# SyncE's first read issued ahead of the u stores, its reads interleaved, and twelve more identity products on TensorE per batch

## The chip, the cores and the metric

The kernel runs on one core of a Trainium2 chip. The metric is the device time of one launch in microseconds (us). Engines: PE is TensorE, DVE is VectorE, ACT is ScalarE, POOL is GpSimd and SP is SyncE, which here only issues DMA transfers.

## What is computed

For each of 64 images with a text of 128 tokens: 196 image tokens (16x16 patches) and 128 text tokens, 324 tokens of width 192, go through one selective-scan (Mamba) block and one feed-forward block. Cut to what matters:

```
h  = concat(patches(x) @ conv_w + pos, emb[rosa(x_txt)])          # 64 x 324 x 192
xz = layernorm(h) @ W_in;  xp, z = silu(xz[:384]), xz[384:]
dt = softplus(x_dbl[:48] @ W_dt + b_dt);  u = dt * xp             # 324 x 384
state = exp(dt * A) * state + u * B        # over tokens, 16 states for each of 384 channels
y  = (sum_n state * C + D * xp) * silu(z);  h = h + layernorm(layernorm(h) + y @ W_out)
h  = h + gelu(layernorm(h) @ W0 + b0) @ W1 + b1
```

## The kernel before, in words

**Stages.** One step of the kernel handles one batch (an image with its text), and 60 of the 64 batches run in a loop of two steps each (`Fori`). In a step s, the scan works on batch b, while the front part (patches, norm, first projections) prepares batch b+2, the `ahead` part prepares dt, u, B and C of batch b+1, and the `behind` part finishes b-1. Each engine has its own program, written out by hand: `for j in range(UNITS)` with 16 units per step, and at each j the pieces of work that stand there. Engines meet only through semaphores, so an engine that waits holds up all that stands behind it in its own program.

**One unit of the scan** (all tiles 128x972: 32 channel rows x 4 states, 3 blocks of channels, 324 tokens):
- POOL `drive` (line 539): dBx = u_rep * B. Four buffers. For the first unit of each of the four chunks it waits for `u_in[chunk]`, the landing of u_rep.
- ACT `decay` (line 638): three activations exp(dt_rep * A) into one of two `states` buffers in PSUM. It waits for `dt_in[chunk]` and for the product two units earlier.
- DVE `scan` (line 1018), then `weigh` (line 1028): the scan over tokens, and its product with C.
- PE `sums` (line 788): three products with `fold` into `y_ps`.

POOL runs three units ahead of DVE, so its unit 13 already starts the next batch: `drive(a, 0)`, which needs `u_in[0]`.

**The way of dt and u.** POOL ends dt (line 603, at j = 7) and u (line 608, at j = 8). Both lie in 128 channels per tile and must be spread over states. SP therefore stores them to DRAM in three pieces each (`blocks(...)`, outermost dimension 4, then 32), and reads them back in four chunks each, every row broadcast to four partitions (`all_states(...)`, 128 partitions, 486 KB). Line 428 stores dt, 433 stores u, 438 reads dt chunks 0 and 1, 443 reads u chunks 0 and 1, 446 to 452 read the rest. A read waits for the store of its piece and for the last use of its buffer. All of them go through SP's one queue.

**PE between the sums.** At j = 2 to 4 stand the logits D0, D1, D2 of dt and the projections Z0, Z1; at j = 12 and 13 the projections M0, M1, M2; at j = 13 also the product with w1 into `y_ps`. Their results go to two PSUM banks in turn (`work[0]`, `work[1]`), and `begin` waits until ACT or DVE has emptied the bank. `fill(bank, n)` issues n products of the identity with itself into a bank that is overwritten right after; each is two matmul records in the profile. Before the change it stands at j = 2 (6), 7 (5) and 8 (5). On ACT the logits are read by lines 681 and 682, Z and M by line 654, and line 727 ends ACT's part of softplus, which POOL's line 592 waits for.

Of the kernel before, what the change touches and what calls it, by code (L numbers as in the profile page):

```python
# [38 lines left out]
QUADS = 4  # L39
CHUNKS = 4  # L40
UNITS = CHUNKS * QUADS
# [54 lines left out]
def wait(eng, sem, value):  # L96
    if not (isinstance(value, int) and value <= 0):
        eng.wait_ge(sem, value)


def build(nc, img_d, txt_d, convw_d, convb_d, pos_d, posid_d, emb_d, win_d, wx_d, wdt_d, bdt_d, alog_d, dskip_d,
# [20 lines left out]
    dt_d = nc.dram_tensor("dt_blocks", (BLOCK, NE_BLOCKS, NTOK), F32).ap()  # L122
    u_d = nc.dram_tensor("u_blocks", (BLOCK, NE_BLOCKS, NTOK), F32).ap()
    bc_d = nc.dram_tensor("bc_rows", (2, STATES, QUADS * NTOK), F32).ap()

    with ExitStack() as ctx:
# [3 lines left out]
        def sem(name):  # L130
            return ctx.enter_context(nc.semaphore(name))
# [60 lines left out]
        def piece(first, n):  # L192
            return big[:, first * UNIT:(first + n) * UNIT]

        dt_rep = piece(0, CHUNKS).rearrange("p (c x) -> p c x", c=CHUNKS)
        u_rep = piece(CHUNKS, CHUNKS).rearrange("p (c x) -> p c x", c=CHUNKS)
# [34 lines left out]
        dt_saved = [sem(f"dt_saved{k}") for k in range(KD)]  # L231
        dt_in = [sem(f"dt_in{i}") for i in range(CHUNKS)]
        u_done = sem("u_done")
        u_saved = [sem(f"u_saved{k}") for k in range(KD)]
        u_in = [sem(f"u_in{i}") for i in range(CHUNKS)]
        dA_done = sem("dA_done")
        dBx_done = sem("dBx_done")
# [64 lines left out]
        def wait_alone(eng, sem, value):  # L302

            if isinstance(value, int):
                wait(eng, sem, value)
            else:
                value = eng.to_reg(value)
                eng.wait_ge(dve_prep, ALL_DVE)
                eng.wait_ge(sem, value)
# [38 lines left out]
        def _(sp):  # L348
# [26 lines left out]
            def blocks(x, k, t0):  # L375
                n = P // BLOCK
                return x[:, n * k:n * k + n, t0:NTOK].rearrange("d i t -> i d t")

            def rows_in(kind, par):
                return bcr[:, par, kind].rearrange("p q t -> p (q t)")  # L380
# [4 lines left out]
            def all_states(x, chunk):  # L385
                some = x[:, ROWS * chunk:ROWS * chunk + ROWS, :].rearrange("d e t -> d (e t)")
                return some[:, None, :].broadcast_to([BLOCK, STATES, UNIT])

            def wait_sp(sem, value):

                wait_alone(sp, sem, value)
                if not isinstance(value, int):
                    sp.wait_ge(dve_prep, ALL_DVE)

            def step(s, load=True):
                f, a, b, c, e = (s.batch.plus(k) for k in (2, 1, 0, -1, -2))
                if s.out:
                    wait_sp(g_drained, e.count(1, 1))
                    bank, uses = s.work(1)
                    wait_sp(drained[bank], uses + 1)  # L400
                    sp.dma_start(out_d[e.index(), 0:NPATCH, :].rearrange("(t p) c -> p t c", p=TP),
                                 obuf[0:TP, e.par, 0:2, :]).then_inc(out_stored[e.par], 16)
                    sp.dma_start(out_d[e.index(), NPATCH:NTOK, :], obuf[:, e.par, 2, :])\
                      .then_inc(out_stored[e.par], 16)
                if s.ahead:

                    bank, uses = s.work("X0")
                    wait_sp(drained[bank], uses + 1)
                    wait_sp(b_in[b.par], b.plus(2).pair_count(16))
                    wait_sp(c_in[b.par], b.plus(2).pair_count(16))  # L410
                    sp.dma_start(bc_d.rearrange("a n (q t) -> (a n q) t", t=NTOK), bc[:]).then_inc(bc_saved, 16)
                    wait_sp(bc_saved, a.count(16, 16))
                    wait_sp(prod_done, c.count(UNITS, UNITS))
                    sp.dma_start(rows_in(0, a.par), all_blocks(0)).then_inc(b_in[a.par], 16)
                    sp.dma_start(rows_in(1, a.par), all_blocks(1)).then_inc(c_in[a.par], 16)

                if s.front and load:
                    bank, uses = s.work("P0")
                    wait_sp(filled[bank], uses + 1)
                    sp.dma_start(img[:, f.par, 0:KT * NPATCH], img_d[f.plus(2).index()].rearrange("p k t -> p (k t)"))\  # L420
                      .then_inc(img_in[f.par], 16)
                if s.ahead:

                    for chunk in range(CHUNKS):
                        wait_sp(dt_in[chunk], b.count(16, 16))
                    wait_sp(dt_done, a.count(1, 1))
                    for k in range(KD):
                        sp.dma_start(blocks(dt_d, k, 1), dt[:, k, 1:NTOK]).then_inc(dt_saved[k], 16)
                    for chunk in range(CHUNKS):
                        wait_sp(u_in[chunk], b.count(16, 16))  # L430
                    wait_sp(u_done, a.count(1, 1))
                    for k in range(KD):
                        sp.dma_start(blocks(u_d, k, 0), u[:, k, :]).then_inc(u_saved[k], 16)
                    for chunk in range(2):

                        wait_sp(dt_saved[chunk], a.count(16, 16))
                        wait_sp(dA_done, b.count(UNITS, QUADS * (chunk + 1)))
                        sp.dma_start(dt_rep[:, chunk, :], all_states(dt_d, chunk)).then_inc(dt_in[chunk], 16)
                    wait_sp(dt_saved[2], a.count(16, 16))
                    for chunk in range(2):  # L440
                        wait_sp(u_saved[chunk], a.count(16, 16))
                        wait_sp(dBx_done, b.count(UNITS, QUADS * (chunk + 1)))
                        sp.dma_start(u_rep[:, chunk, :], all_states(u_d, chunk)).then_inc(u_in[chunk], 16)
                    wait_sp(u_saved[2], a.count(16, 16))
                    wait_sp(dBx_done, b.count(UNITS, QUADS * 3))
                    sp.dma_start(u_rep[:, 2, :], all_states(u_d, 2)).then_inc(u_in[2], 16)
                    wait_sp(dA_done, b.count(UNITS, QUADS * 3))
                    sp.dma_start(dt_rep[:, 2, :], all_states(dt_d, 2)).then_inc(dt_in[2], 16)
                    wait_sp(dBx_done, b.count(UNITS, UNITS))
                    sp.dma_start(u_rep[:, 3, :], all_states(u_d, 3)).then_inc(u_in[3], 16)  # L450
                    wait_sp(dA_done, b.count(UNITS, UNITS))
                    sp.dma_start(dt_rep[:, 3, :], all_states(dt_d, 3)).then_inc(dt_in[3], 16)
# [307 lines left out]
        def _(pe):  # L760
# [7 lines left out]
            def begin(s, item):  # L768

                bank, uses = s.work(item)  # L770
                wait(pe, drained[bank], uses)
                return work[bank], filled[bank]
# [20 lines left out]
            def step(s):  # L793
                f, a, c = s.batch.plus(2), s.batch.plus(1), s.batch.plus(-1)

                def fill(bank, n):

                    for _ in range(n):
                        nc.tensor.matmul(bank[:, 0:P], ident[:], ident[:], start=True, stop=True)  # L799

                def project(item, names, weights, x, first=0):
                    for m in names:
                        bank, full = begin(s, f"{item}{m}")
                        n0 = (first + m) * P
                        for k in range(2):
                            last = nc.tensor.matmul(bank[:, 0:NTOK], weights[:, k, n0:n0 + P], x[:, k, :],  # L806
                                                    start=(k == 0), stop=(k == 1))
                        last.then_inc(full, 1)

                def logits(names):  # L810
                    for k in names:
                        bank, full = begin(s, f"D{k}")
                        nc.tensor.matmul(bank[:, 0:NTOK], w_dt[:, k * P:(k + 1) * P], dt_rows, start=True, stop=True)\  # L813
                            .then_inc(full, 1)
# [17 lines left out]
                for j in range(UNITS):  # L832
# [19 lines left out]
                    if j == 2 and s.ahead:  # L852
                        fill(begin(s, "D0")[0], 6)
                        pe.wait_ge(rows_done, a.count(1, 1))
                        logits((0,))
                    if j == 3 and s.ahead:
                        logits((1, 2))
                    if j == 4 and s.ahead:
                        project("Z", (0, 1), w_in, xT, KD)
                    if j == 5 and s.front:  # L860
# [24 lines left out]
                    if j == 12 and s.front:  # L885
                        wait_drained(pe, s, "T0")
                        wait_drained(pe, s, "T1")
                        project("M", (0, 1), w_in, xT)
                    if j == 13 and s.front:
                        project("M", (2,), w_in, xT)  # L890
                    if j == 13 and s.behind:

# [265 lines left out]
```

## Time and profile before

| | us |
|---|---|
| median of 3 runs (lowest, highest) | 4308.43 (4300.08, 4311.48) |
| the profiled execution's own time | 4307.64 |
| its span, first to last instruction | 4305.9 |
| mean granted TensorE clock | 0.895 of full speed |
| busy: PE, DVE, POOL, ACT | 3717.3, 3847.1, 3744.3, 3340.6 |

The span is 64 steps of some 65 us. The span and the execution's own time differ by 1.7 us. A row of the timeline gives the start, the length, the engine, the line, the operation, output<-input, and in brackets the idle time just before it and who ended it. PE's clock stands as a share: 1.00 is 2.4 GHz and 0.50 is 1.2 GHz.

### The profile page before, as it was taken

What the parts mean: (1) busy time and instruction counts of PE and PEld (TensorE: products, weight loads), DVE (VectorE), ACT (ScalarE), POOL (GpSimd) and SP (SyncE); (2) the same over time, 40 slices, a digit from 0 to 9 for tenths busy, and PEclk for the clock granted to TensorE, in tenths of its full rate; (3) what the DMA queues carried; (4) which work ended last, traced back from release to release, by engine and by line L of the source; (5) the groups of instructions that cost most, each with busy time, mean ns of one, the idle gap of its engine ahead of it and who ended that gap; (6) DMA issues with size and microseconds to landing.
All of it is one profiled execution on the core that took longest, in us unless ns stands there. A gap on an engine that the chain in (4) does not pass through costs nothing.

```text
span 4305.9 us, 67840 instructions
## 1 busy us (share of the span) xinstructions
PE 3717.3 (86%) x18213; PEld 2275.7 (53%) x18213; DVE 3847.1 (89%) x3768; ACT 3340.6 (78%) x6023; POOL 3744.3 (87%) x2786
## 2 busy tenths in 40 slices
PE   2788888889889889889889889889888888888886
PEld 2355555555555555555555555555555555555554
DVE  6899989999999999989989989989989999999986
ACT  2587888787787787787788788888887787787784
POOL 3789899889889889889889889889888898898884
PEclk8699999898898898888988988988989999988988
DMA  2332332332332332332332332332333333323320
GB/s 69 124 120 90 127 119 90 125 119 90 126 119 89 127 119 88 128 118 88 128 116 90 128 111 95 128 107 100 128 106 100 128 100 106 128 95 111 123 99 16
DMA packets 187986, 464.60 MB, mean 108 GB/s; under 512 B 23702, under 2 KB 97237, under 8 KB 187953
## 3 DMA queue, kind: packets, MB, share of 16 engines
q1 hardware_dynamic: 182352, 463.54, 32.2%
q0 software_dynamic: 5600, 0.67, 0.2%
q8 instruction: 14, 0.23, 0.0%
q14 instruction: 20, 0.16, 0.0%
HBM read 388.14 MB, written 82.18 MB: 109 GB/s over the span
## 4 chain that ended last, share of the span: by engine, by line
PE 33%; DVE 22%; issue 17%; ACT 14%; POOL 9%; DMA 4%; DVEq 1%; POOLq 0%; ACTq 0%; SPq 0%
PE work L806 15%; DVE states L1018 14%; PE y_ps L788 8%; ACT states L638 6%; POOL big L539 5%; PE work L866 4%; DVE big L1028 3%; DMA big<-u_blocks 2%; PE y_ps L787 2%; ACT xn L645 2%; DMA u_blocks<-u 2%; ACT L745 1%; PE y_ps L828 1%; PE work L820 1%; DVE stats L1008 1%
## 5 line engine op out<-in xcount | busy, mean ns | idle before, releaser
L539 POOL TENSOR_TENSOR big<-big,bcr 128x972 f32<-128x972 f32 x1024 | 2296.8, 2261 | 274.5 <-DMA big<-u_blocks 212.5
L1018 DVE TENSOR_TENSOR_SCAN states<-states,big 128x972 f32<-128x972 f32 x1024 | 2235.2, 2183 | 248.6 <-ACT states L638 183.8
L638 ACT ACTIVATE states<-big,A 128x324 f32<-128x324 f32 x3072 | 1463.7, 524 | 245.7 <-DVE big L1028 236.2
L1028 DVE TENSOR_TENSOR big<-states,bcr 128x972 f32<-128x972 f32 x1024 | 1193.1, 1165 | 80.5
L788 PE MATMUL y_ps<-big,fold 128*32 128x324 f32 x6144 | 919.4, 473 | 206.4 <-DVE big L1028 205.0
L806 PE MATMUL work<-xT,w_in 96*128 96x324 f32 x1536 | 636.5, 564 | 173.3 <-ACT xz L654 171.4
L806 PEld LDWEIGHTS work<-xT,w_in 96*128 96x128 f32 x1536 | 341.6, 237 | 455.9 <-ACT xz L654 207.7
L788 PEld LDWEIGHTS y_ps<-big,fold 128*32 128x32 f32 x6144 | 182.5, 110 | 661.9 <-DVE big L1028 342.2
L806 PE MATMUL work<-x2T,w 96*128 96x324 f32 x1536 | 471.3, 451 | 7.5 <-ACT gT L663 6.8
L806 PEld LDWEIGHTS work<-x2T,w 96*128 96x128 f32 x1536 | 277.7, 190 | 203.5 <-issue 92.6
L828 PEld LDWEIGHTS y_ps<-w,gT 128*128 128x128 f32 x1536 | 361.2, 256 | 23.3 <-issue 8.3
L828 PE MATMUL y_ps<-w,gT 128*128 128x192 f32 x1536 | 365.6, 414 | 6.6 <-ACT gT L744 6.6
L799 PEld LDWEIGHTS work<-ident 128*128 128x128 f32 x2048 | 252.2, 197 | 137.0 <-issue 70.7
L799 PE MATMUL work<-ident 128*128 128x128 f32 x2048 | 289.1, 291 | 31.3 <-ACT xz L654 30.8
L654 ACT ACTIVATE xz<-work 128x324 f32<-128x324 f32 x384 | 161.2, 438 | 182.7 <-PE work L806 181.2
L866 PEld LDWEIGHTS work<-convw,img 128*128 128x128 f32 x1536 | 270.2, 205 | 52.9 <-issue 52.9
L663 ACT ACTIVATE gT<-work,b 128x324 f32<-128x324 f32 x384 | 201.2, 528 | 124.8 <-PE work L806 119.4
L866 PE MATMUL work<-convw,img 128*128 128x192 f32 x1536 | 288.7, 348 | 0.4 <-DVE row_table L961 0.4
L681 ACT ACTIVATE th<-work,b_dt 128x324 f32<-128x324 f32 x192 | 101.9, 530 | 186.8 <-PE work L813 182.0
L645 ACT ACTIVATE xn<-res,shift,rstd 128x192 f32<-128x192 f32 x384 | 180.9, 535 | 28.0 <-POOL shift L528 27.5
L787 PE MATMUL y_ps<-xz,d_diag 128*128 128x324 f32 x384 | 178.2, 551 | 14.8 <-DVE big L1028 14.8
L592 POOL TENSOR_TENSOR corr<-th,corr 128x972 f32<-128x972 f32 x64 | 144.1, 2251 | 43.3 <-ACT corr L727 43.3
(131 smaller groups left out, 4600.8 us busy)
## 6 DMA issues: line engine op xcount, KB each, us to landing
big<-dt_blocks SPq DMA_DIRECT2D x256, 486.0 KB, 8.6
big<-u_blocks SPq DMA_DIRECT2D x256, 486.0 KB, 6.9
bcr<-bc_rows SPq DMA_DIRECT2D x128, 648.0 KB, 4.3
img<-img_dram SPq DMA_DIRECT2D x64, 588.0 KB, 3.8
u_blocks<-u SPq DMA_DIRECT2D x192, 162.0 KB
dt_blocks<-dt SPq DMA_DIRECT2D x192, 161.5 KB
out_dram<-obuf SPq DMA_DIRECT2D x64, 147.0 KB
out_dram<-obuf SPq DMA_DIRECT2D x64, 96.0 KB
```

The costliest lines, as they stand in the source:

```text
L539: nc.gpsimd.tensor_tensor(rows3(dBx[:, r, :]), rows3(u_rep[:, chunk, :]), bcr[:, b.par, 0, q, None, :].broadcast_to([P, ROWS, NTOK]), ALU. ...
L638: last = nc.scalar.activation(states[:, buf, t], dt_rep[:, chunk, t], ACT.Exp, scale=A[:, e, q:q + 1])
L645: nc.scalar.activation(out[:, t, :], x[:, t, :], ACT.Identity, bias=shift[:, which, t:t + 1], scale=rstd[:, which, t:t + 1]).then_inc(done, 1)
L663: nc.scalar.activation(gT[:, m, :], bank[:, 0:NTOK], ACT.Identity, bias=b0[:, m:m + 1])\
L787: nc.tensor.matmul(y, d_diag[:, k, :], xz[:, b.par, k, :], start=True, stop=False)
L788: last = nc.tensor.matmul(y[BLOCK * i:BLOCK * i + BLOCK, :], fold[:], prod[:, j % PRODS, r * NTOK:(r + 1) * NTOK], start=False, stop=(q == ...
L799: nc.tensor.matmul(bank[:, 0:P], ident[:], ident[:], start=True, stop=True)
L806: last = nc.tensor.matmul(bank[:, 0:NTOK], weights[:, k, n0:n0 + P], x[:, k, :], start=(k == 0), stop=(k == 1))
L828: last = nc.tensor.matmul(bank[:, i * C:(i + 1) * C], x[:, k, t0:t0 + P], weights[:, k, :], start=(k == 0), stop=(k == n - 1))
L866: last = nc.tensor.matmul(bank[:, t * C:(t + 1) * C], img[:, f.par, t0:t0 + P], convw[:, k, :], start=(k == 0), stop=(k == KT - 1))
L1018: nc.vector.tensor_tensor_scan(states[:, buf, 0:UNIT], states[:, buf, 0:UNIT], dBx[:, j % DRIVES, :], 0.0, ALU.mult, ALU.add).then_inc(sca ...
L1028: nc.vector.tensor_tensor(rows3(prod[:, r, :]), rows3(states[:, buf, 0:UNIT]), bcr[:, b.par, 1, q, None, :].broadcast_to([P, ROWS, NTOK]), ...
```

## The change

On SP, the read of dt's chunk 0 now stands between the stores of dt and the stores of u, and the remaining reads of chunks 0 and 1 alternate: u0, dt1, u1, where they were dt0, dt1, u0, u1. The reads of chunks 2 and 3 keep their order. On PE, three identity products go in ahead of D1, five ahead of the sums that stand before Z0 and Z1, and four ahead of M2. Nothing is removed, and nobody reads what the products write.

```diff
                     for k in range(KD):
                         sp.dma_start(blocks(dt_d, k, 1), dt[:, k, 1:NTOK]).then_inc(dt_saved[k], 16)
+
+                    wait_sp(dt_saved[0], a.count(16, 16))
+                    wait_sp(dA_done, b.count(UNITS, QUADS))
+                    sp.dma_start(dt_rep[:, 0, :], all_states(dt_d, 0)).then_inc(dt_in[0], 16)
                     for chunk in range(CHUNKS):
                         wait_sp(u_in[chunk], b.count(16, 16))
                     wait_sp(u_done, a.count(1, 1))
                     for k in range(KD):
                         sp.dma_start(blocks(u_d, k, 0), u[:, k, :]).then_inc(u_saved[k], 16)
-                    for chunk in range(2):
-
-                        wait_sp(dt_saved[chunk], a.count(16, 16))
-                        wait_sp(dA_done, b.count(UNITS, QUADS * (chunk + 1)))
-                        sp.dma_start(dt_rep[:, chunk, :], all_states(dt_d, chunk)).then_inc(dt_in[chunk], 16)
+                    wait_sp(u_saved[0], a.count(16, 16))
+                    wait_sp(dBx_done, b.count(UNITS, QUADS))
+                    sp.dma_start(u_rep[:, 0, :], all_states(u_d, 0)).then_inc(u_in[0], 16)
+
+                    wait_sp(dt_saved[1], a.count(16, 16))
+                    wait_sp(dA_done, b.count(UNITS, QUADS * 2))
+                    sp.dma_start(dt_rep[:, 1, :], all_states(dt_d, 1)).then_inc(dt_in[1], 16)
+                    wait_sp(u_saved[1], a.count(16, 16))
+                    wait_sp(dBx_done, b.count(UNITS, QUADS * 2))
+                    sp.dma_start(u_rep[:, 1, :], all_states(u_d, 1)).then_inc(u_in[1], 16)
                     wait_sp(dt_saved[2], a.count(16, 16))
-                    for chunk in range(2):
-                        wait_sp(u_saved[chunk], a.count(16, 16))
-                        wait_sp(dBx_done, b.count(UNITS, QUADS * (chunk + 1)))
-                        sp.dma_start(u_rep[:, chunk, :], all_states(u_d, chunk)).then_inc(u_in[chunk], 16)
                     wait_sp(u_saved[2], a.count(16, 16))
...
                     if j == 3 and s.ahead:
+                        fill(begin(s, "D1")[0], 3)
                         logits((1, 2))
+                        fill(begin(s, "Z0")[0], 5)
...
                     if j == 13 and s.front:
+                        fill(begin(s, "M2")[0], 4)
                         project("M", (2,), w_in, xT)
```

SP's program in one step before the change, from the stores of dt on; `big` is the tile that holds dt_rep and u_rep, and the last two numbers of a 972-wide row are its partitions and elements:

```order
L428 DMA dt_blocks<-dt 4x32x323 x3
L433 DMA u_blocks<-u 4x32x324 x3
L438 DMA big<-dt_blocks 128x1x972 x2
L443 DMA big<-u_blocks 128x1x972 x2
L446 DMA big<-u_blocks 128x1x972
L448 DMA big<-dt_blocks 128x1x972
L450 DMA big<-u_blocks 128x1x972
L452 DMA big<-dt_blocks 128x1x972
```

The same place of SP's program with the change:

```order
L428 DMA dt_blocks<-dt 4x32x323 x3
L432 DMA big<-dt_blocks 128x1x972
L437 DMA u_blocks<-u 4x32x324 x3
L440 DMA big<-u_blocks 128x1x972
L444 DMA big<-dt_blocks 128x1x972
L447 DMA big<-u_blocks 128x1x972
L451 DMA big<-u_blocks 128x1x972
L453 DMA big<-dt_blocks 128x1x972
```

Ahead of the first read of u there stood six stores and two reads; now there stand six stores and one read, and that read is ahead of the u stores.

PE's program before, from the sums of j = 2 to those of j = 4 (w_dt are the logits D1 and D2, w_in the projections Z0 and Z1):

```order
L788 MATMUL y_ps<-big,fold 32x324 x3
L813 MATMUL work<-dt_rows,w_dt 128x324 x2
L788 MATMUL y_ps<-big,fold 32x324 x3
L806 MATMUL work<-xT,w_in 128x324 x4
L788 MATMUL y_ps<-big,fold 32x324
```

The same stretch with the change, where lines are five to seven higher:

```order
L793 MATMUL y_ps<-big,fold 32x324 x3
L804 MATMUL work<-ident 128x128 x3
L818 MATMUL work<-dt_rows,w_dt 128x324 x2
L804 MATMUL work<-ident 128x128 x5
L793 MATMUL y_ps<-big,fold 32x324 x3
L811 MATMUL work<-xT,w_in 128x324 x4
L793 MATMUL y_ps<-big,fold 32x324
```

Eight identity products have come in, five of them ahead of the sums, and these five wait for ACT to empty D1's bank.

## Rows read from the trace of the kernel before

**Rows 1.** Waits of POOL over the span: total us, times, longest.

```profile
POOL big L539 <- DMA big<-u_blocks: 212.5, 51, 15.4
POOL big L539 <- DVE states L1018: 45.7, 18, 4.0
POOL corr L592 <- ACT corr L727: 43.3, 40, 21.4
```

**Rows 2.** Timeline of POOL, 2043 to 2069 us.

```profile
2041.88 2.25 POOL L603 TENSOR_TENSOR dt<-dt,corr 128x972 f32<-128x972 f32 x1
...
2052.10 6.69 POOL L539 TENSOR_TENSOR big<-big,bcr 128x972 f32<-128x972 f32 x3
2062.57 6.72 POOL L539 TENSOR_TENSOR big<-big,bcr 128x972 f32<-128x972 f32 x3 [3.78 <-DVE states L1018]
```

**Rows 3.** Timeline of SP's queue, 2043 to 2069 us.

```profile
2044.20 1.77 SPq L428 DMA_DIRECT2D dt_blocks<-dt  x3
2048.74 1.66 SPq L433 DMA_DIRECT2D u_blocks<-u  x3
2050.67 1.35 SPq L438 DMA_DIRECT2D big<-dt_blocks  x2
2054.59 2.42 SPq L443 DMA_DIRECT2D big<-u_blocks  x2
```

**Rows 4.** Reads of one step by tile: issue time, then us to landing.

```profile
L438 SPq DMA_DIRECT2D big<-dt_blocks x2: 547/556/566, 2050.7 to 2051.5; - x2
...
DMA to landing us min/median/max: 9.2/9.4/9.6
...
L443 SPq DMA_DIRECT2D big<-u_blocks x1: 513/513/513, 2054.6 to 2054.6; - x1
...
DMA to landing us min/median/max: 7.7/7.7/7.7
```

**Rows 5.** One stretch: us, busy times, then PEclk, DMA share and GB/s.

```profile
2045.00:2049.00 4.00, 3.66 (x23) 2.18 (x20) 3.90 (x3) 3.08 (x8) 4.00 (x3) 1.00 0.22 67
```

**Rows 6.** Another stretch of the same step, the same columns.

```profile
2019.00:2029.20 10.20, 10.20 (x26) 4.63 (x21) 9.11 (x9) 7.69 (x15) 9.14 (x8) 0.50 0.00 0
```

**Rows 7.** Timeline around units 2 to 4 of that step, and one warm projection.

```profile
2011.54 1.60 PE L799 MATMUL work<-ident 128*128 128x128 f32 x12
...
2015.91 1.35 PE L813 MATMUL work<-dt_rows,w_dt 48*128 48x324 f32 x4
2018.60 1.00 PE L788 MATMUL y_ps<-big,fold 128*32 128x324 f32 x6 [1.34 <-DVE big L1028]
2019.53 4.69 PE L806 MATMUL work<-xT,w_in 96*128 96x324 f32 x8
...
2029.20 2.26 POOL L592 TENSOR_TENSOR corr<-th,corr 128x972 f32<-128x972 f32 x1 [0.91 <-ACT corr L727]
...
2052.39 2.45 PE L806 MATMUL work<-xT,w_in 96*128 96x324 f32 x8
```

**Rows 8.** Timeline around unit 13: M2 on PE, then the last scan.

```profile
2058.62 1.36 PE L806 MATMUL work<-xT,w_in 96*128 96x324 f32 x4 [3.11 <-ACT xz L654]
...
2060.47 1.44 ACT L638 ACTIVATE states<-big,A 128x324 f32<-128x324 f32 x3
...
2063.64 2.18 DVE L1018 TENSOR_TENSOR_SCAN states<-states,big 128x972 f32<-128x972 f32 x1
...
3873.27 2.53 PE L806 MATMUL work<-xT,w_in 96*128 96x324 f32 x4 [2.05 <-ACT xz L654]
```

**Rows 9.** Another kind of step, 3817 to 3881 us: waits, then POOL's timeline.

```profile
DVE states L1018 <- POOL big L539: 2.9, 2, 1.9
...
ACT xn L645 <- POOL shift L528: 2.6, 2, 2.2
...
3814.39 2.31 POOL L539 TENSOR_TENSOR big<-big,bcr 128x972 f32<-128x972 f32 x1 [4.15 <-DMA big<-u_blocks]
...
3878.76 2.29 POOL L539 TENSOR_TENSOR big<-big,bcr 128x972 f32<-128x972 f32 x1 [3.89 <-DMA big<-u_blocks]
```

## The prediction

> **What bounds the kernel now.** DVE and POOL are both busy for close to nine tenths of the span, so the busy shares name no bound. I went first to the waits of POOL over the whole span [rows 1]. Two of its rows are one and the same wait: the first product of the next batch, `drive(a, 0)`, cannot start. It is put down to the read of u 51 times and to DVE 18 times. The timeline of one step shows why I count both as the read: POOL is done at 2058.79 (2052.10 + 6.69), stands still for 3.78 us and starts at 2062.57 [rows 2]. The landing of u0 is at 2054.6 + 7.7 = 2062.3 [rows 4]. So about 3.8 us of each step are lost there, and they are lost on an engine that is otherwise hardly idle.
>
> Is this wait on the path? Follow it round. POOL ends dt at 2041.88 + 2.25 = 2044.13 [rows 2], and SP starts to store dt at 2044.20 [rows 3], only 0.07 later. u0 lands 18.2 us after the end of dt, POOL starts 0.3 us after that, and from there POOL works on to the next dt. That is a closed loop of POOL and the transfers: POOL's work fixes when dt is stored, and the stores fix when POOL may start the next batch. In another kind of step, near 3817 us, the reader sees the loop by itself: POOL's starts are 3878.76 - 3814.39 = 64.37 us apart, DVE waits for POOL (1.9 us at one place), and ACT waits for POOL as well (2.2 us) [rows 9]. There POOL and its transfers alone set the pace. In the steps around 2000 us a second wait joins: POOL waits 0.91 us for ACT's corr [rows 7]. Over the span those waits come to 43.3 us, of which 21.4 are a single one [rows 1], too long for a step's wait, which I take for the start-up. That leaves 21.9 us, or 0.35 us for each of 62 steps. So a step is 64.37 + 0.35 = 64.7 us on average.
>
> **The reads: where u0's 18.2 us go.** The landings are strikingly even. dt0 lands at 2050.7 + 9.2 = 2059.9, dt1 at 2051.5 + 9.6 = 2061.1 and u0 at 2062.3 [rows 4]. They are 1.2 us apart although u0 was issued 3 us after dt1. I read this as a line in which each read stands behind what was issued ahead of it and costs 1.2 us. What stands at the head of the line is the stores: while only stores run, the DMA share is 0.22 at 67 GB/s [rows 5], so about a quarter of the 16 DMA engines works, and those are full. Six stores of 162 KB (128 x 324 x 4 bytes) at 67 to 75 GB/s are some 13 to 14 us, from 2045 to about 2059, just ahead of dt0's landing.
>
> The Trainium skill says the same of the mechanism ("DMA: Bandwidth & Descriptors", section "Why a DMA increments its semaphore by 16 and not by 1"): a copy issued by SP is spread over the largest number of engines up to 16 that divides the outermost dimension of both sides. The outermost dimension of the stores is 4, which would be four engines, and the trace's 0.22 agrees.
>
> Before the change u0 stands behind six stores and two reads. After it, it stands behind six stores and one read. dt0 is issued as soon as its store has landed, by about 2046.5 (2044.2 + 162 KB at about 70 GB/s). SP waits for that landing with the u stores queued behind, but they go out only at 2048.74 [rows 3], when u is ready, so this new wait on SP costs nothing. dt0's transfer puts the u stores 1.2 us back in the line. SP gets to u0 1.2 us later, but no dt1 is ahead of it any more. Sum: six stores, then dt0 and u0, so u0 lands at 2062.3 - 1.2 = 2061.1. **Term 1: -1.2 us in each of 62 steps, -74 us.** dt1 lands at 2062.3 instead, and ACT needs it only four units into the next batch; dt0 lands far earlier. What if the line is not a line? Bounds: 0 if the landing of u0 does not move, and -3.8 us a step if u0 were to land before POOL is ready.
>
> The skill's page has a formula too (same page, section "Anatomy of one DMA — SWDGE (gpsimd) path"): 2.0 us plus the bytes at 436 GB/s. By it a read of 486 KB would take 3.1 us, and term 1 would be nearer its far bound. It is stated for another issuing path and for a transfer alone, and the row has 7.7 us.
>
> **The products at j = 3.** Six fills took 1.60 us at full clock [rows 7], 0.267 each. PE stands idle 1.34 us ahead of the sums at 2018.60, and then, from 2019.0 to 2029.2, the granted clock is 0.50 [rows 6], which is 1.2 GHz. So Z0 and Z1 take 4.69 us, where the same shape at full clock takes 2.45 [rows 7]. With the change: D1 and D2 end at 2015.91 + 0.80 + 1.35 = 2018.1, ACT empties D1 at about 2018.4 (as D1 is ready 0.7 us before D2), five fills take 1.33, the sums 0.75, and Z starts at 2020.5 instead of 2019.53. If the clock stays at 2.4 GHz, Z ends at 2023.0 instead of 2024.2. I take this case, because the idle time ahead of the fall is what the fills occupy. ACT's corr then comes 1.2 us earlier. **Term 2: the remaining waits of POOL for corr go, -22 us**, lower bound 0.
>
> **The products at j = 13.** Here PE's idle time (3.11 us) is a wait for ACT to empty M0's bank, and the fills wait for the same bank. They come after the idle time, not in it, and only put M2 off. From M2's start to the last scan are 2063.64 - 2058.62 = 5.02 us. With four fills at full clock (1.07), M2 at half clock (half of 4.69, 2.35), ACT's copy (0.4) and decay (1.44) [rows 8] this becomes 5.3: DVE is 0.3 us late. With everything at half clock (fills 2.04, M2 2.53 as at 3873.27) it becomes 6.4: DVE is 1.4 us late. DVE has a reserve: the 1.9 us that it waits for POOL, less 1.2, leaves 0.7 [rows 9]. So only part comes through; I take 0.2 us a step, from bounds of 0 and 1.4. **Term 3: +12 us.** With Z faster, PE also has more idle time before j = 8, and in some steps the low clock may come there, on the way from the second norm to gelu. **Term 4: another 0.2 us a step, +12 us**, from bounds of 0 and 1.
>
> **Sum.** -74 - 22 + 12 + 12 = -72. From the profiled execution's own 4307.6 that gives 4236 us; the median of the runs shown is 0.8 above it, so 4237 us. A step would be 63.5 to 63.6 us.
>
> **Rivals.**
> *The products eat the reads' gain.* The u0 read comes earlier, but the loop of DVE and ACT cannot follow: DVE is 1.4 us late at the last scan in most steps, or a low clock sits on the way to gelu. For it speaks that PE works without a pause from M2 far into the next step; against it DVE's reserve in rows 9. Half of terms 1 and 2 is lost and more of term 3 comes in: -96 + 74 = -22, 4285 us.
> *The read's place does not matter.* If the reads share the engines in turns instead of standing in line, or if the stores take the time that the read gives up, u0 lands when it did. Then only the corr waits go, less term 3: 4298 us. Against it speak the even 1.2 us.
> *Slower: the clock falls all the same at j = 4.* Then five fills at half clock take 2.5 us, and Z starts 2.4 us late and is no faster. The point from which it decides: Z saves 2.24 us at full clock, so Z's start may slip by that much and no more. The price is 2.4 us on the way to corr, which POOL already waits for. If it holds in half of the steps, less term 1, that is 31 x 2.4 = +74 with term 1 of no use there: about 4345 us; in all of them, 4455.
>
> The skill speaks for this last danger ("TensorE: Matmul & The Clock Gate", section "HAM oscillation — how this bites in real kernels"): a kernel that idles PE again and again meets the half clock after each pause. This change leaves the 3.11 us pause at j = 13 in place, and by that rule the fall there stays.
>
> **How the numbers follow.** Forecast 0.56, products eat the gain 0.21, place does not matter 0.10, slower by the clock or by something unseen 0.13. The forecast's own range is 4208 (terms 1 and 2 in full) to 4265. To leave out no more than 2 in 10 the whole range goes from 4203 to 4296. A measurement of this kernel can tell about 0.3%, 13 us, from no change. Faster by more takes the forecast, three quarters of the first rival and a part of the second: 0.77. Within 13 us: 0.12. Slower: 0.11.
>
> **What the profile would show.** Term 1: POOL's wait ahead of `drive(a, 0)` falls from about 3.8 to about 2.6 us, u0's read is issued about 1 us later and lands 1.2 us earlier after dt. Term 2: PEclk is 1.00 while Z0 and Z1 run, they take about 2.5 us, and the row of POOL waiting for corr shrinks to its start-up wait. Term 3: DVE waits for ACT ahead of the last scan of a step, by 0.3 to 1.4 us. Term 4: PEclk 0.50 between the sums at j = 6 and the second norm's transposes in some steps. Wrong would be: u0's landing unmoved after the end of dt, or Z at half clock, or waits of DVE for ACT that grow by over 1 us a step.

## The result and the profile after

| | before | after |
|---|---|---|
| median, us (lowest, highest; 4 runs each) | 4306.04 (4300.08, 4311.48) | 4234.77 (4233.31, 4238.38) |
| span of the profiled execution, us | 4305.9 | 4232.6 |
| mean granted TensorE clock | 0.895 | 0.956 |

The ratio is 0.985, with an interval from 0.9827 to 0.9872: 71 us less. The forecast was 4237. The number came out closely, its terms did not: that is what the rest is about. The kernel before was run again beside each group of experiments (medians 4302.69, 4306.36 and 4309.79), and the ratios below are against those runs.

The page of the kernel after (span, clock, the chain by engine, and groups with count, busy time, mean and the idle time before them):

```profile
span 4232.6 us, 70970 instructions
...
PEclk9799999999999999999999999999999999999998
...
PE 40%; ACT 26%; issue 15%; DVE 15%; POOL 3%; DMA 1%; ACTq 0%; DVEq 0%; SPq 0%; POOLq 0%
...
L544 POOL TENSOR_TENSOR big<-big,bcr 128x972 f32<-128x972 f32 x1024 | 2296.6, 2259 | 173.7 <-DMA big<-u_blocks 154.1
...
L597 POOL TENSOR_TENSOR corr<-th,corr 128x972 f32<-128x972 f32 x64 | 144.3, 2254 | 43.5 <-ACT corr L732 43.3
```

POOL's wait for u0 is now 154.1 us (and 6.0 put down to DVE), where [rows 1] has 212.5 and 45.7 for the same wait. Its wait for corr is as large as before, 43.3. And POOL is only 3% of the chain that ended last, where it was 9%: PE and ACT now hold two thirds of it.

POOL in one step near 2000 us; the counterparts are [rows 2] and the corr row of [rows 7]:

```profile
2007.10 2.25 POOL L608 TENSOR_TENSOR dt<-dt,corr 128x972 f32<-128x972 f32 x1
...
2017.35 6.67 POOL L544 TENSOR_TENSOR big<-big,bcr 128x972 f32<-128x972 f32 x3
2026.21 8.93 POOL L544 TENSOR_TENSOR big<-big,bcr 128x972 f32<-128x972 f32 x4 [2.19 <-DMA big<-u_blocks]
...
2058.19 2.26 POOL L597 TENSOR_TENSOR corr<-th,corr 128x972 f32<-128x972 f32 x1 [0.38 <-ACT corr L732]
```

SP's queue in the same step, and the landings of u0 and of dt1, to be set beside [rows 3] and [rows 4]:

```profile
2009.42 1.77 SPq L428 DMA_DIRECT2D dt_blocks<-dt  x3
2013.80 0.57 SPq L432 DMA_DIRECT2D big<-dt_blocks  x1
2014.85 1.84 SPq L437 DMA_DIRECT2D u_blocks<-u  x3
2021.08 0.56 SPq L440 DMA_DIRECT2D big<-u_blocks  x1
2021.88 0.56 SPq L444 DMA_DIRECT2D big<-dt_blocks  x1
```

```profile
L440 SPq DMA_DIRECT2D big<-u_blocks x1: 562/562/562, 2021.1 to 2021.1; - x1
...
DMA to landing us min/median/max: 4.8/4.8/4.8
...
L444 SPq DMA_DIRECT2D big<-dt_blocks x1: 558/558/558, 2021.9 to 2021.9; - x1
...
DMA to landing us min/median/max: 5.3/5.3/5.3
```

dt ends at 2009.35. u0's read goes out 11.7 us later (before: 10.5) and lands 4.8 us after that (before: 7.7). So u0 lands at 2025.9, 16.5 us after the end of dt, where it was 18.2. These steps are typical: over 57 steps of each trace the medians are 16.6 and 18.4. dt1 lands 1.3 us behind u0.

PE around Z0 and Z1 of one step, and at M2, for [rows 7] and [rows 8]:

```profile
1985.03 1.38 PE L804 MATMUL work<-ident 128*128 128x128 f32 x10 [0.50 <-ACT relu L687]
1986.34 0.75 PE L793 MATMUL y_ps<-big,fold 128*32 128x324 f32 x6
1987.01 2.45 PE L811 MATMUL work<-xT,w_in 96*128 96x324 f32 x8
...
1999.76 1.38 PE L804 MATMUL work<-ident 128*128 128x128 f32 x10 [1.49 <-ACT xz L659]
...
2019.64 0.75 PE L793 MATMUL y_ps<-big,fold 128*32 128x324 f32 x6 [0.27 <-DVE big L1036]
2023.17 2.06 PE L804 MATMUL work<-ident 128*128 128x128 f32 x8 [2.78 <-ACT xz L659]
2025.02 2.06 PE L811 MATMUL work<-xT,w_in 96*128 96x324 f32 x4
```

Stretches of that step (us, busy times of PE, PEld, DVE, ACT and POOL, then PEclk, DMA share and GB/s), for [rows 6]:

```profile
1987.00:1989.40 2.40, 2.40 (x12) 1.45 (x9) 2.30 (x3) 1.91 (x5) 1.37 (x2) 1.00 0.00 0
1991.50:2001.50 10.00, 8.51 (x58) 6.16 (x56) 9.64 (x19) 9.88 (x15) 9.33 (x10) 1.00 0.19 60
...
2023.20:2026.50 3.30, 3.30 (x11) 2.83 (x12) 1.85 (x2) 1.58 (x4) 1.11 (x2) 0.50 1.00 354
2026.50:2029.00 2.50, 2.50 (x15) 2.28 (x14) 1.75 (x3) 1.88 (x5) 2.50 (x2) 0.97 0.89 330
```

The half clock is gone from Z0 and Z1, and it has not moved to where the second norm's transposes are. It stays behind PE's longest pause of the step, the 2.78 us ahead of M2. The four products stand in that stretch and take 2.06 us, where four at full clock would take 1.07 (0.267 each in [rows 7]).

DVE at units 12, 14 and 15 of the step. In a step of before the same three waited 0.39 us (for POOL), 2.12 us (for ACT) and not at all [rows 8]:

```profile
2016.12 2.19 DVE L1026 TENSOR_TENSOR_SCAN states<-states,big 128x972 f32<-128x972 f32 x1 [1.00 <-POOL big L544]
...
2024.81 2.19 DVE L1026 TENSOR_TENSOR_SCAN states<-states,big 128x972 f32<-128x972 f32 x1 [1.45 <-ACT states L643]
...
2028.92 2.19 DVE L1026 TENSOR_TENSOR_SCAN states<-states,big 128x972 f32<-128x972 f32 x1 [0.64 <-ACT states L643]
```

The 0.64 us ahead of the last scan are new; 34 of 53 steps in the middle have such a wait. In return DVE's two waits for ACT just after Z (0.77 and 0.82 us in a step of before) are gone.

### The profile page after: what moved, and what is told of

Same layout as the page of the kernel before. It is cut to its first block, busy times and chain, and to the rows that moved or that the text cites. A ratio compares the mean times of both kernels' runs of the same rounds, so it can differ in the third digit from the quotient of the medians.

```text
span 4232.6 us, 70970 instructions
## 1 busy us (share of the span) xinstructions
PE 3672.5 (87%) x19749; PEld 2342.0 (55%) x19749; DVE 3842.7 (91%) x3768; ACT 3334.3 (79%) x6023; POOL 3747.1 (89%) x2786
## 4 chain that ended last, share of the span: by engine, by line
PE 40%; ACT 26%; issue 15%; DVE 15%; POOL 3%; DMA 1%; ACTq 0%; DVEq 0%; SPq 0%; POOLq 0%
PE work L811 17%; ACT states L643 10%; PE y_ps L793 8%; DVE states L1026 8%; PE work L804 6%; PE y_ps L833 4%; DVE big L1036 2%; ACT xn L650 2%; PE work L825 2%; POOL big L544 2%; ACT L750 2%; ACT L739 2%; ACT L734 2%; ACT th L730 1%; ACT th L728 1%
## 5 line engine op out<-in xcount | busy, mean ns | idle before, releaser
L544 POOL TENSOR_TENSOR big<-big,bcr 128x972 f32<-128x972 f32 x1024 | 2296.6, 2259 | 173.7 <-DMA big<-u_blocks 154.1
L793 PE MATMUL y_ps<-big,fold 128*32 128x324 f32 x6144 | 852.5, 451 | 92.6 <-DVE big L1036 92.4
L804 PE MATMUL work<-ident 128*128 128x128 f32 x3584 | 539.5, 300 | 294.2 <-ACT xz L659 261.9
L804 PEld LDWEIGHTS work<-ident 128*128 128x128 f32 x3584 | 463.0, 204 | 504.3 <-ACT xz L659 335.1
L811 PE MATMUL work<-xT,w_in 96*128 96x324 f32 x1536 | 544.3, 496 | 1.1 <-ACT xT L681 1.1
L811 PEld LDWEIGHTS work<-xT,w_in 96*128 96x128 f32 x1536 | 302.1, 211 | 201.4 <-issue 125.7
L833 PEld LDWEIGHTS y_ps<-w,gT 128*128 128x128 f32 x1536 | 300.1, 219 | 29.7 <-issue 18.8
L833 PE MATMUL y_ps<-w,gT 128*128 128x192 f32 x1536 | 300.8, 359 | 6.3 <-ACT gT L749 6.3
L873 PE MATMUL work<-convw,img 128*128 128x192 f32 x1536 | 268.8, 332 | 0.4 <-DVE row_table L969 0.4
L873 PEld LDWEIGHTS work<-convw,img 128*128 128x128 f32 x1536 | 250.1, 191 | 33.3 <-issue 33.2
L825 PE MATMUL work<-ident,xn 98*96 98x98 f32 (+1 forms) x768 | 110.1, 267 | 86.0 <-ACT xn L650 65.2
L597 POOL TENSOR_TENSOR corr<-th,corr 128x972 f32<-128x972 f32 x64 | 144.3, 2254 | 43.5 <-ACT corr L732 43.3
```

The costliest lines, as they stand in the source:

```text
L544: nc.gpsimd.tensor_tensor(rows3(dBx[:, r, :]), rows3(u_rep[:, chunk, :]), bcr[:, b.par, 0, q, None, :].broadcast_to([P, ROWS, NTOK]), ALU. ...
L793: last = nc.tensor.matmul(y[BLOCK * i:BLOCK * i + BLOCK, :], fold[:], prod[:, j % PRODS, r * NTOK:(r + 1) * NTOK], start=False, stop=(q == ...
L825: last = nc.tensor.transpose(bank[0:CH, t0:t0 + n], x[0:n, t, k * CH:(k + 1) * CH], ident[0:n, 0:n])
L833: last = nc.tensor.matmul(bank[:, i * C:(i + 1) * C], x[:, k, t0:t0 + P], weights[:, k, :], start=(k == 0), stop=(k == n - 1))
L873: last = nc.tensor.matmul(bank[:, t * C:(t + 1) * C], img[:, f.par, t0:t0 + P], convw[:, k, :], start=(k == 0), stop=(k == KT - 1))
```

## The experiments

Two theories were to be told apart first. A: the kernel has two loops of nearly one length, so that reads and products need each other. B is the prediction's: each has a gain of its own, the gains add up, and the reads bring most.

### The reads alone

```diff
 # the change without its products
-                        fill(begin(s, "D1")[0], 3)
-                        fill(begin(s, "Z0")[0], 5)
-                        fill(begin(s, "M2")[0], 4)
```

> Only SyncE's new order, none of the twelve added products. Theory A (two loops that need each other): u0 lands some 16.7 us after the end of dt, as with the whole change, but Z0 and Z1 still run at half clock, POOL waits longer for ACT's corr, and the loop of ACT and DVE holds most of the gain back: 4270 to 4295 us. Theory B (the parts add up, and the reads carry the change): POOL's loop is 1.6 us shorter in each step, 4220 to 4245 us.

Measured: 4301.82 us (4272.33 to 4313.15), ratio 0.9995 (0.9972 to 1.0017). No gain that can be told from none. Both ranges missed, B's (4220 to 4245) by far; what A said would hold the gain back came, and held back all of it. The waits of POOL say why the reads' gain did not arrive:

```profile
POOL corr L597 <- ACT corr L732: 151.6, 64, 18.4
POOL big L544 <- DMA big<-u_blocks: 145.7, 61, 14.7
```

PE's timeline in a step of this kernel:

```profile
2019.49 1.01 PE L793 MATMUL y_ps<-big,fold 128*32 128x324 f32 x6 [1.34 <-DVE big L1033]
2020.43 4.69 PE L811 MATMUL work<-xT,w_in 96*128 96x324 f32 x8
```

u0 does land earlier: POOL waits 145.7 us for it (and 10.6 put down to DVE) instead of some 258. What it wins there it loses again at corr, 151.6 us instead of 43.3, because ACT is as late as before, behind Z0 and Z1 at half clock. The steps in the middle are as long as before, 64.85 us (scan to scan 2003.07, 2067.91, 2132.78). So there were two loops of nearly one length: POOL with its transfers, and PE, ACT and DVE round Z. Shortening one moved next to nothing. The profiled execution took 4312.95 us, near the upper end of the twelve; no profile shows what the shortest, 4272.33 us at a granted clock of 0.900, does otherwise.

### The eight products at j = 3 alone

```diff
 # the kernel before, plus
+                        fill(begin(s, "D1")[0], 3)
                         logits((1, 2))
+                        fill(begin(s, "Z0")[0], 5)
```

> Only the eight products at j = 3 (three ahead of D1, five ahead of Z0), with the old order of reads and nothing at j = 13. Theory A: Z0 and Z1 run at 2.4 GHz and POOL's waits for corr are gone, but POOL's loop with the reads stays at 64.4 us a step: about 4285 us, and DVE waits for POOL by about 2 us a step. Theory B: the same, since the reads would carry the change: 4285 to 4306 us. If the products carried it, 4240 us.

Measured: 4285.76 us (4279.66 to 4294.46), ratio 0.9966 (0.9951 to 0.9982), as A expected, and at the edge of B's 4285 to 4306, so the time alone does not tell the two apart. Waits of this kernel:

```profile
POOL big L539 <- DMA big<-u_blocks: 246.2, 61, 15.4
...
DVE states L1020 <- POOL big L539: 161.9, 124, 3.4
...
POOL corr L592 <- ACT corr L727: 26.4, 7, 23.2
```

This is the mirror image. The corr waits are gone but for the start-up, and now everybody waits for POOL: DVE 161.9 us, 124 times. The loop of POOL and its transfers sets the pace alone, at 64.4 us a step on average.

### The four products ahead of M2 alone

```diff
 # the kernel before, plus
+                        fill(begin(s, "M2")[0], 4)
                         project("M", (2,), w_in, xT)
```

> Only the four products ahead of M2, old order of reads, nothing at j = 3. Both theories: pure extra work behind PE's idle time, M2 ends 1.1 to 2 us later, DVE waits 0.3 to 1.4 us for ACT ahead of the last scan; no change or slower, 4300 to 4330 us. A rival: the products let the clock rise earlier, so that it would be faster than 4295 us.

Measured: 4312.07 us (4308.1 to 4314.5), ratio 1.0024 (1.0011 to 1.0038): 10 us slower, in the range expected. Here all 53 steps in the middle have a wait of DVE ahead of the last scan, 0.65 us on average.

### The change without the four products

```diff
 # the change, but
-                        fill(begin(s, "M2")[0], 4)
```

> The whole change without the four products ahead of M2. Theory A: DVE's waits ahead of the last scan (0.5 to 1.0 us in two steps of three) go, a step falls from 63.6 to about 63.2 us, 4205 to 4225 us. Rival: with less work on PE the granted clock falls in more places and the time is that of the whole change or worse, 4235 us and more.

Measured: 4210.42 us (4208.8 to 4212.78), ratio 0.9795 (0.977 to 0.9821). As A expected. M2 in a step of it:

```profile
2010.41 2.53 PE L811 MATMUL work<-xT,w_in 96*128 96x324 f32 x4 [2.74 <-ACT xz L659]
```

Two things follow. First, the four products cost 24 us in the change (0.985 less 0.9795, times some 4304), 0.4 us a step. M2 is at half clock here as well, but the last scan waits for nothing. Second, reads and eight products together bring 88 us, where alone they bring 2 and 15. About four fifths of the gain belongs to neither by itself.

### The line of reads

Without the four products, two orders of SP: dt1's read ahead of u0's, and u0's ahead of both reads of dt.

```diff
 # dt1 first (without the four products)
+  dt_rep[:, 1, :] <- all_states(dt_d, 1)
   u_rep[:, 0, :] <- all_states(u_d, 0)
-  dt_rep[:, 1, :] <- all_states(dt_d, 1)
```

> The kernel with the reads and the products at j = 3, without those at j = 13 (4210 us), with one thing undone: dt1 is read ahead of u0 again, while dt0 stays ahead of the u stores. If each read costs u0 its place in a line (1.2 us), u0 lands about 17.8 us after the end of dt instead of 16.6, and the step, which POOL's loop sets, gets 1.0 to 1.2 us longer: 4265 to 4285 us. If it is dt0's early start that brings the gain, because it keeps reads away from the stores, u0 lands at 16.6 to 17.0 and the time is 4210 to 4230 us.

Measured: 4264.9 us (4261.52 to 4271.89), ratio 0.9918 (0.9891 to 0.9944). The reads in SP's queue, u0's landing, and POOL in the same step:

```profile
2033.15 0.91 SPq L440 DMA_DIRECT2D big<-dt_blocks  x1
2037.23 0.56 SPq L443 DMA_DIRECT2D big<-u_blocks  x1
```

```profile
L443 SPq DMA_DIRECT2D big<-u_blocks x1: 558/558/558, 2037.2 to 2037.2; - x1
...
DMA to landing us min/median/max: 6.4/6.4/6.4
```

```profile
2023.32 2.24 POOL L607 TENSOR_TENSOR dt<-dt,corr 128x972 f32<-128x972 f32 x1
...
2043.95 2.30 POOL L543 TENSOR_TENSOR big<-big,bcr 128x972 f32<-128x972 f32 x1 [3.69 <-DMA big<-u_blocks]
```

u0's read goes out 11.7 us after the end of dt, as it does in the change, but takes 6.4 us instead of 4.8, and POOL waits 3.69 us. One read of 486 KB that was issued four us before is enough. This step is on the long side: over 57 steps the median of u0's landing is 17.8 us after the end of dt, against 16.5 with u0 ahead of dt1. That is the line, at the 1.2 us expected of it, and it is worth 53 us here (0.9918 less 0.9795). The 17.8 also part the two things done to SP: the kernel before has the same reads ahead of u0 and lands it at 18.4, so moving dt0's read ahead of the u stores brings 0.6 us, and dt1's place the rest.

```diff
 # u0 first (without the four products)
   u_blocks <- u (x3)
   u_rep[:, 0, :] <- all_states(u_d, 0)
+  dt_rep[:, 0, :] <- all_states(dt_d, 0)     # was ahead of the u stores
   dt_rep[:, 1, :] <- all_states(dt_d, 1)
```

> The same base (4210 us), but dt0 is not read ahead of the u stores: the order is stores of dt, stores of u, u0, dt0, dt1, u1. In a line u0 has six stores and no read ahead of it and lands 1.2 us earlier, about 15.4 us after the end of dt. If POOL's loop still sets the step: 4140 to 4150 us. If the loop through ACT and PE sets it (POOL waits 0.4 us for corr in most steps): POOL's wait for u0 falls and that for corr grows by as much, 4195 to 4210 us. This second one is what I expect.

Measured: 4217.92 us (4214.62 to 4220.36), ratio 0.9807 (0.9779 to 0.9836). POOL after u0's landing:

```profile
2018.93 6.68 POOL L542 TENSOR_TENSOR big<-big,bcr 128x972 f32<-128x972 f32 x3 [0.42 <-DMA big<-u_blocks]
```

Waits of POOL over the span:

```profile
POOL xn L584 <- ACT xn L648: 88.8, 62, 1.7
...
POOL corr L595 <- ACT corr L730: 52.4, 62, 20.6
```

The time missed the range expected. u0 lands 14.8 us after the end of dt (2013.94 + 4.7 less 2003.81; the median of 57 steps is 15.2), earlier still, and POOL's wait for it is 0.42 us in this step and 60.8 over the span. The time does not fall: POOL waits for ACT in place of the read. Little of that stands at corr, where it was expected (52.4 us, where the kernel with dt0 first has 39.4), most at `xn`, ACT's part of the norm that POOL takes up (88.8 us in 62 waits, where that kernel has 11.4 in 25). Without the products at j = 13 the loop of POOL is no longer the bound, and further work on the reads is worth nothing.

### The three products ahead of D1

```diff
 # without the four products, and
-                        fill(begin(s, "D1")[0], 3)
```

> The same base (4210 us) without the three products ahead of D1; five ahead of Z0 remain. Theory: the three cost ACT 0.7 us of waiting for D1, which goes on to the second norm and to corr; without them POOL's waits for ACT go and the time is 4185 to 4205 us. Rival: the five alone do not keep the clock up, Z0 and Z1 are at half clock again, 4280 to 4310 us.

Measured: 4210.94 us, ratio 0.979 (0.976 to 0.982): the same as with them, and not the gain expected. Five of the six executions took 4204.66 to 4221.57 us at a granted clock of 0.945 to 0.948; one took 4274.38 at 0.932, it is not in the ratio, and no profile shows it. But for that one, the three are neither needed for the clock nor on the path. The five ahead of Z do the work.

### Products in PE's pause

The four products wait for the bank that ACT empties, so they come behind the pause. These come in it: they write a free bank of `y_ps`.

```diff
 # the change, but ahead of M2
-                        fill(begin(s, "M2")[0], 4)
+                    if j == 13 and s.front and s.scan and s.behind:
+                        pe.wait_ge(y_read, s.batch.count(KD, 2))
+                        fill(free_bank(s.batch), 10)
```

> The same base (4210 us) with ten products in PE's idle time before M2, not after it: they go to the y_ps bank that DVE has just emptied, ahead of the wait for M0's bank. Theory: the granted clock stays at 1.00 through M2 and the product with w1, M2 takes 1.3 us, PE's pile of work into the next step ends 1.5 to 2 us earlier, and what waits for D0 comes earlier: 4180 to 4205 us. Rival: the ten products run past the moment at which M0's bank is empty and put M2 off as the four did, 4215 to 4235 us.

Measured: 4336.01 us (4330.23 to 4354.47), ratio 1.0095 (1.0063 to 1.0126): slower than before, against the expectation. PE in one step, and the clock of two stretches (columns as above):

```profile
2005.41 2.50 PE L804 MATMUL y_ps<-ident 128*128 128x128 f32 x20
2008.28 1.36 PE L811 MATMUL work<-xT,w_in 96*128 96x324 f32 x4 [0.38 <-ACT xz L659]
...
2020.69 0.81 PE L792 MATMUL y_ps<-xz,d_diag 128*128 128x324 f32 x2 [1.29 <-DVE big L1038]
...
2029.72 0.75 PE L793 MATMUL y_ps<-big,fold 128*32 128x324 f32 x6 [1.47 <-DVE big L1038]
...
2038.13 3.64 PE L811 MATMUL work<-xT,w_in 96*128 96x324 f32 x8
```

```profile
2005.40:2020.00 14.60, 13.63 (x87) 10.32 (x84) 12.82 (x10) 12.67 (x20) 11.79 (x6) 1.00 0.74 261
2029.70:2040.00 10.30, 10.28 (x36) 6.34 (x37) 9.54 (x6) 6.02 (x13) 8.85 (x10) 0.53 0.05 20
```

In the place itself it works: M2 is at full clock. But now the clock falls at j = 3, behind the pauses of 1.29 and 1.47 us, and D1, D2, the five products and the first part of Z run at half clock there (Z takes 3.64 us, between the 2.45 and 4.69 of the two clocks). Without the four products the fall at j = 13 was harmless, since DVE had room there. At j = 3 it is on the way to corr: this step takes 67.2 us. The kernel shows the price by itself, as the fall does not come in every step: leaving out the first two steps and the last two, the 23 with the full clock at that place take 63.0 or 63.1 us, and the 36 with the half clock 65.6, 67.2 or, three times, 68.4.

So the pause at j = 3 was filled as well:

```diff
 # the same, and at j = 2
                         logits((0,))
+                        fill(begin(s, "D1")[0], 5)
```

> The kernel with ten products in the idle time before M2 (4336 us, where PE came to D0 earlier, then stood idle 1.4 us ahead of the sums of j = 3 and met the half clock while Z0 and Z1 ran) with five more products in just that idle time, right behind D0. Theory (the loss was only the fall of the clock after that pause): PEclk stays at 1.00 through Z0 and Z1 and at 54 to 61 us of the step, no steps of 65 to 67 us are left, 4180 to 4210 us. Rival: the fall comes back at yet another place, or the products put the sums of j = 3 and D1 off, 4230 us and more.

Measured: 4200.11 us (4197.59 to 4203.98), ratio 0.9748 (0.973 to 0.9766). In the range of the theory, and the fastest version. PE in a step of it:

```profile
2006.40 2.50 PE L804 MATMUL y_ps<-ident 128*128 128x128 f32 x20
...
2021.79 0.81 PE L792 MATMUL y_ps<-xz,d_diag 128*128 128x324 f32 x2 [1.46 <-DVE big L1039]
...
2029.28 1.38 PE L804 MATMUL work<-ident 128*128 128x128 f32 x10
...
2036.06 2.45 PE L811 MATMUL work<-xT,w_in 96*128 96x324 f32 x8
```

The pause of 1.46 us is still there, the second one isn't, and the clock holds: 0.985 over the span. But for one, the steps in the middle are all 63.0 us long. That is no shorter than the better half of the steps without the four products (62.97 and 63.32 in turn), so the clock is no longer what sets the step.

> The same with u0 as the first read after the stores (u0, dt0, dt1, u1), which takes 1.3 us more off the way from dt to u0. If with the clock held up POOL's loop is what sets the step, this gives 0.5 to 1.2 us a step, 4130 to 4170 us. If ACT and DVE set it, the same time as the kernel beside it.

This one (the last kernel with u0's read first) measured 4203.89 us (4201.04 to 4205.34), ratio 0.9757 (0.9739 to 0.9775): the same. It settles that POOL's loop does not set the 63.0 us either. Which loop of DVE, ACT and PE does was not tried; in each step DVE waits 1.0 us for POOL at unit 12 and 1.4 us for ACT at unit 14.

## Why the prediction came out

The number is in part luck: two of its terms were taken for independent and are not, and two others missed in opposite directions by the same amount.

**What bounds the kernel.** Half right. The loop of POOL and the transfers is real, and 64.37 us was its length. The failed step is "So a step is 64.37 + 0.35 = 64.7 us on average": the second wait, for corr, was read as a small addition to one loop. It was the sign of a second loop of 64.85 us, which had its own length: with the reads alone the first loop is shorter and the steps stay at 64.85. A step in which only the first binds is that of [rows 9], one in which the second does that of [rows 7].

**Term 1, -74.** The mechanism is shown: u0 lands 1.7 us earlier after dt instead of 1.2 (16.5 against 18.2), and dt1's read ahead of it costs 1.2 of them back. The term is mis-attributed: alone it is worth 2 us with an interval that includes zero, and only with Z at full clock does it count. The other 0.5 us come with dt0's read ahead of the u stores, which the prediction took to be neutral. Its wait on SP was priced at nothing and is not: dt0's read goes out 4.4 us after the first store, not 2.3, and the u stores 5.5 us after the end of dt, where it was 4.6. That is more than made up behind it; how, no kernel shows.

The prediction gave a figure by the Trainium skill ("DMA: Bandwidth & Descriptors", section "Anatomy of one DMA — SWDGE (gpsimd) path"), an estimate of 3.1 us for such a read. The measured 4.8, 6.4 and 7.7 us, with none, one and two reads issued between the u stores and it, decide against its use here.

**Term 2, -22.** The clock at Z did what was expected: 1.00 and 2.45 us. "The remaining waits of POOL for corr go" is a second step that failed. They went in the kernel without the new order of reads (26.4 us, all but start-up), but in the change they are 43.3 us as before. POOL comes to corr 1.1 us earlier, ACT as well, and so a wait of some 0.4 us is left in most steps. The real worth of the term is that ACT and DVE could follow POOL: 15 us alone, and 86 us on top of the reads. The prediction priced this as two summands. A step is as long as the longer of two loops, and the right sum came from the fact that both loops were shortened by about 1.2 us or more.

**Term 3, +12.** Right in kind, mis-sized: it measured +24, 0.4 us a step. DVE is 0.5 to 1.0 us late at the last scan in two steps of three. The products stand behind the pause, in the half clock, as the prediction said. The Trainium skill ("TensorE: Matmul & The Clock Gate", section "HAM oscillation — how this bites in real kernels") describes a kernel that waits for data in each turn of its loop and starts the next turn at the half clock every time. The trace agrees for the long pause, with 0.50 behind the 2.78 us. It does not bear out "after each pause", as the prediction puts it: behind the 1.49 us at 1999.76 the clock stays at 1.00.

**Term 4, +12.** It measured zero: PEclk is 1.00 from 1991.5 to 2001.5, and no low clock comes at that place in any of 53 steps in the middle.

**The sum.** The steps are 63.6 us long on average, and 63.5 to 63.6 were forecast. Terms 3 and 4 together were 24 and are 24, by a cancellation. Terms 1 and 2 were 96 and are 88 (by the ratio) to 92 (by the medians). The lower end of the forecast's own range, 4208, is called "terms 1 and 2 in full"; 96 us less than 4308 would be 4212. The number was right for reasons that are right only in part.

**The rivals.** "The read's place does not matter" is refuted by the kernel with dt1 first. "The clock falls all the same at j = 4" did not happen in the change, but it did in the kernel with products in the pause, and its steps of 67.2 us are 2.4 us above the steps of before, as priced. "The products eat the gain" is true of the four only, with 24 of the 74 us that it priced.

## What to carry to other kernels

Where an engine has two waits per step, on two different partners, ask for each what the step's length would be if it alone were left. If the two lengths are within a per cent, as here, an edit on one may be worth next to nothing (2 and 15 us) and the two together much more (88). Try them in pairs before you drop either. Put products that are to keep the clock into the pause, on a bank that is free, and look afterwards at the next pause of the step: the fall can move from a place with room to one on the path.

## What the runs showed of the hardware

- Filling one pause of PE moved the half clock to a place some 25 us later, and cost 3% (4336 against 4210 us). Five more products, 1.38 us long, brought it back and a little more (4200). Between these two kernels the work that matters is the same.
- The clock can be at 2.4 GHz with a pause of 1.46 us in the step. It fell in the kernel that had a second one, of 1.47 us, at j = 3. The traces show this, not why.
- A read of 486 KB puts off a read behind it by about 1.2 us, at both distances at which they were issued here (dt1 lands 1.3 us behind u0 when issued 0.8 us later; u0 lands 1.2 us later, by the medians, with dt1 issued 4 us ahead of it).
- The traces do not show when a store lands, only when the read that waits for it goes out. The reads of u's chunks 1 and 2, which wait for the second and third u store, go out 2.6 us apart before (median of 57 steps) and 2.1 us apart in the change and with dt1 first. The two reads that are issued right behind the stores before may slow them; no kernel isolates it.
